# Weights of the later transform points prepared on GpSimd instead of VectorE

**Profile.** The page is one execution under the profiler, slowest core; times in us unless marked ns, Lnnn a source line. Parts: engine busy times, 40 slices in busy tenths (PEclk is TensorE's granted clock), DMA queues, the critical chain, the costliest instruction groups (busy, mean ns, idle before and its releaser), DMA issues.

```text
span 1501.3 us, 50141 instructions
## 1 busy us (share of the span) xinstructions
PE 1439.6 (96%) x21648; PEld 1372.5 (91%) x21648; DVE 1373.4 (91%) x2804; ACT 912.7 (61%) x1538; POOL 93.5 (6%) x133
## 2 busy tenths in 40 slices
PE   1499999999999999999999999999999999999998
PEld 0399999999999999999999999999999999999997
DVE  7988989989898998989999898998989899898995
ACT  6275573846648385673947658485674947658332
POOL 1010010101001010010101001010000101001000
PEclk9999999999999999999999999999999999999999
DMA  6454738547385654838556374745728456474442
GB/s 184 124 147 119 223 108 232 141 146 210 77 241 132 188 153 127 229 89 247 138 163 181 95 226 128 216 134 139 226 72 259 132 166 170 116 218 116 132 108 90
DMA packets 85086, 238.00 MB, mean 159 GB/s; under 512 B 14720, under 2 KB 14848, under 8 KB 78720
## 3 DMA queue, kind: packets, MB, share of 16 engines
q1 hardware_dynamic: 84864, 234.79, 55.9%
HBM read 79.17 MB, written 77.07 MB: 104 GB/s over the span
## 4 chain that ended last, share of the span: by engine, by line
PE 83%; DVE 7%; ACT 4%; DMA 2%; issue 2%; SPq 1%; POOL 1%; ACTq 0%; DVEq 0%; POOLq 0%
PE ps L367 83%; ACT unread L432 1%; DVE va L668 1%; DMA xt<-x 1%; ACT unread L416 1%; DMA out<-xt 1%; DVE xt L703 1%; DVE diff L633 1%; DVE vr L668 1%; DVE v L657 1%; ACT va L485 0%; DVE rest L677 0%; DVE v L659 0%; DVE v L655 0%; ACT unsummed L439 0%
## 5 line engine op out<-in xcount | busy, mean ns | idle before, releaser
L367 PE MATMUL ps<-va,ua 128*128 128x227 f16 (+3 forms) x13824 | 1088.5, 250 | 18.2 <-DVE va L668 14.0
L367 PEld LDWEIGHTS ps<-va,ua 128*128 128x128 f16 (+1 forms) x13824 | 883.9, 104 | 79.2 <-issue 36.6
L497 ACT ACTIVATE prod<-ps,unscale 128x448 f32<-128x448 f32 (+1 forms) x576 | 325.4, 581 | 353.0 <-PE ps L367 351.0
L367 PE MATMUL ps<-st,ur 128*128 128x227 f16 (+3 forms) x4608 | 486.5, 249 | 0.0
L367 PEld LDWEIGHTS ps<-st,ur 128*128 128x128 f16 (+1 forms) x4608 | 315.3, 103 | 1.9
L367 PE MATMUL ps<-st,ul 128*128 128x227 f16 (+3 forms) x1536 | 288.7, 249 | 0.0
L367 PE MATMUL ps<-st,us 128*128 128x227 f16 (+3 forms) x1536 | 287.9, 249 | 0.0
L668 DVE SCALAR_TENSOR_TENSOR va<-v,rstd,va 128x1008 f16<-128x1008 f32 (+1 forms) x128 | 185.1, 1446 | 87.6 <-ACT va L485 87.5
L485 ACT ACTIVATE va<-v,rstd 128x1008 f16<-128x1008 f32 (+1 forms) x128 | 162.8, 1271 | 120.4 <-DVE v L661 120.4
L703 DVE SCALAR_TENSOR_TENSOR xt<-part,biases,xt 128x896 f32<-128x896 f32 (+1 forms) x192 | 199.1, 1037 | 0.1
L633 DVE TENSOR_TENSOR diff<-xt 128x896 f32<-128x896 f32 (+1 forms) x192 | 186.9, 974 | 0.2
(11 more groups left out here) (74 smaller groups left out, 646.8 us busy)
## 6 DMA issues: line engine op xcount, KB each, us to landing
xt<-x SPq DMA_DIRECT2D x32, 1232.0 KB, 8.9
st<-vr SPq DMA_DIRECT2D x192, 171.1 KB, 3.2
out<-xt SPq DMA_DIRECT2D x64, 448.0 KB, 4.8
st<-vr SPq DMA_DIRECT2D x192, 128.4 KB, 3.0
out<-xt SPq DMA_DIRECT2D x64, 336.0 KB, 4.0
xt<-x SPq DMA_DIRECT2D x32, 616.0 KB, 12.8
out<-xt SPq DMA_DIRECT2D x64, 224.0 KB, 3.0
st<-vr SPq DMA_DIRECT2D x64, 171.0 KB, 3.8
```

Source lines behind the costliest of these rows:

```text
L367: mm = nc.tensor.matmul(ps[at, CHAINS * t + chain, 0:n * WP - 1], lhs, tile_of(i, which, kx), start=(stage == 0 and i_term == 0), stop=(i_ ...
L497: nc.scalar.mul(prod[:, t, stage, :, 0:n * W].rearrange("p b (t c) -> p b t c", c=W), sums[:, :, :, 0:W], unscale[:, c:c + 1])\
```

**Timings so far.**

- Time, median of 3 runs (lowest, highest): 1505.88 us (1503.08, 1507.93)
- The profiled execution: its time, its span: 1503.09 us, 1501.3 us
- PE busy: 1439.6 us (96%)
- DVE busy: 1373.4 us (91%)
- ACT busy: 912.7 us (61%)
- POOL busy: 93.5 us (6%)
- PE busy in 0 to 50, 50 to 60, 60 to 70 us of the span: 4.20, 5.27, 5.82 us
- PE busy in 70 to 200, 200 to 1501 us: 130.0, 1294.4 us
- granted TensorE clock, whole span: 0.999
- a 576-element operation of DVE on the weights (lines 752 to 758), most often: 0.75 to 0.76 us

**Reference program.**

```python
# x: (32, 192, 56, 56) float32; weight: (192, 192 * 9); bias: (192,)
def _gn(v, G=32, eps=1e-5):
    g = v.reshape(B_, G, C_ // G, H_, W_)
    m = jnp.mean(g, axis=(2, 3, 4), keepdims=True)
    s = jnp.var(g, axis=(2, 3, 4), keepdims=True)
    return ((g - m) / jnp.sqrt(s + eps)).reshape(v.shape)
...
    xp = jnp.pad(x, ((0, 0), (0, 0), (1, 1), (1, 1)))
    patches = jnp.stack([xp[:, :, i:i + 56, j:j + 56] for i in range(3) for j in range(3)], axis=2)
    out = jnp.einsum('bkl,ok->bol', patches.reshape(32, 192 * 9, 56 * 56), weight) + bias[None, :, None]
...
    x = x + _L0_conv_ref(_gn(x), L0_conv_weight, L0_conv_bias)
```

**Modification.** The weight steps named in the diff are done by GpSimd: for points three and four the planes and both halves of the rest channels and the stacked copies; for the last two points everything. GpSimd scales the planes in place first, then takes the high half as a copy and the low half as a difference. VectorE keeps points one and two and the first 128 channels of points three and four. TensorE and SyncE wait on the new semaphore. GpSimd's own steps are linked by a semaphore, one after the other. The split of the first mean stands ahead of this work, and the split of the first spread between its second and third operation.

```diff
--- before.py
+++ after.py
@@ -183,6 +183,9 @@
         columns_ready = sem("columns_ready")
         weights_summed = sem("weights_summed")
         weights_ready = sem("weights_ready")
+        planes_ready = sem("planes_ready")
+        weights_pool = sem("weights_pool")
+        late_weights_ready = sem("late_weights_ready")
         summed = sem("summed")
         moments_out = sem("moments_out")
         mats_ready = sem("mats_ready")
@@ -289,7 +292,8 @@
                     sp.sem_inc(y_stored[par][t], CREDIT)
             sp.wait_ge(low_ready[R], 1)
             stack(0, 0)
-            sp.wait_ge(weights_ready, STAGES)
+            sp.wait_ge(weights_ready, STAGES - 1)
+            sp.wait_ge(late_weights_ready, STAGES - 1)
 
             def body(m, first=False, last=False):
                 for par in (0, 1):
@@ -397,7 +401,9 @@
                             if (j, stage, t) == (2, 2, A) and not last:
                                 average(n + 1, 1)
                             if k == 0 and t == A:
-                                pe.wait_ge(weights_ready, stage + 1)
+                                pe.wait_ge(weights_ready, min(stage, 1) + 1)
+                                if stage:
+                                    pe.wait_ge(late_weights_ready, stage)
                             pe.wait_ge(copied[t], STAGES * k + stage + 1)
                             stage_of_products(stage, t, j)
 
@@ -589,8 +595,55 @@
 
             pool.wait_ge(const_loaded, 64)
             nc.gpsimd.tensor_copy(mats[:], wide_mats[:]).then_inc(mats_ready, 1)
-            for p in range(PAIRS):
-                pool.wait_ge(summed, SUMS * p + (7 if p else 9))
+            weight_steps = [0]
+
+            def link(ins):
+
+                weight_steps[0] += 1
+                ins.then_inc(weights_pool, 1)
+                pool.wait_ge(weights_pool, weight_steps[0])
+
+            def scale(c, stage):
+                _, _, planes, f = u_parts(c, stage)
+                link(nc.gpsimd.tensor_scalar(planes, planes, f, None, ALU.mult))
+
+            def high_low(c, stage):
+                high_, low_, planes, _ = u_parts(c, stage)
+                link(nc.gpsimd.tensor_copy(high_, planes))
+                link(nc.gpsimd.tensor_tensor(low_, planes, high_, ALU.subtract))
+
+            def stack_weights(stage):
+                slots = slice(2 * stage, 2 * stage + 2)
+                for i in (0, 1):
+                    mine = slice(i * REST, (i + 1) * REST)
+                    link(nc.gpsimd.tensor_copy(us[mine, slots], low_rest[mine, slots, i]))
+                link(nc.gpsimd.tensor_copy(ul[:, slots], low_rest[:, slots, KX - 1]))
+                pool.sem_inc(late_weights_ready, 1)
+
+            def rest_planes():
+
+                g1 = wc[1][:, 1].rearrange("p k o -> p (k o)")
+                plus1, plus2, minus1, minus2 = (u[1][:, s] for s in range(4))
+                for to, from_, times in ((minus1, plus1, 2.0), (minus2, plus2, -2.0)):
+                    link(nc.gpsimd.tensor_scalar(to, g1, times, None, ALU.mult))
+                    link(nc.gpsimd.tensor_tensor(to, to, from_, ALU.add))
+
+            pool.wait_ge(summed, 9)
+            split(0, 0, split_mean)
+            pool.wait_ge(planes_ready, 1)
+            scale(0, 2)
+            scale(1, 2)
+            pool.wait_ge(spread_ready, 1)
+            split(0, 1, split_spread)
+            rest_planes()
+            scale(1, 1)
+            high_low(1, 1)
+            stack_weights(1)
+            high_low(0, 2)
+            high_low(1, 2)
+            stack_weights(2)
+            for p in range(1, PAIRS):
+                pool.wait_ge(summed, SUMS * p + 7)
                 split(p, 0, split_mean)
                 pool.wait_ge(spread_ready, p + 1)
                 split(p, 1, split_spread)
@@ -778,10 +831,10 @@
                 planes(c, 0)
                 high_weights(c, 0)
                 low_weights(c, 0)
+            dve.sem_inc(planes_ready, 1)
             stack_weights(0)
-            for c in (0, 1):
-                planes(c, 1)
-                high_weights(c, 1)
+            planes(0, 1)
+            high_weights(0, 1)
 
             dve.wait_ge(const_loaded, 64)
             dve.wait_ge(mean_ready, 1)
@@ -793,15 +846,8 @@
                     for step in (1, 2, 3, 4):
                         inverse(0, step)
                     low_weights(0, 1)
-                elif t == A:
-                    low_weights(1, 1)
-                else:
-                    stack_weights(1)
+                    dve.sem_inc(weights_ready, 1)
                 low(0, t, 0, 0)
-            for c in (0, 1):
-                high_weights(c, 2)
-                low_weights(c, 2)
-            stack_weights(2)
 
             differences(1, R, 0, 1)
             quads(1, R, 0, 1)
```

**After the run.** Change in run time: +0.97%.

| | before | after |
|---|---|---|
| Time, median of 6 runs (lowest, highest) | 1505.49 us (1503.08, 1507.93) | 1519.61 us (1517.40, 1524.59) |
| Ratio (95% interval) | | 1.0097 (1.0079 to 1.0115) |
| TensorE's first matmul (step 0, part A) | 52.89 us | 70.49 us |
| TensorE's stage 1 starts | 69.29 us | 85.19 us |
| TensorE's stage 2 starts | 79.38 us | 93.64 us |

The change made the kernel slower by 14 us. All of it is there when TensorE begins stage 2 of step 0, 14.3 us later than before. The profiled execution of after is the slowest of its six (1524.59 us); after 200 us it has 13.2 us of TensorE idle time where before has 6.9, and the median run, 5.0 us faster, cannot have all of that excess; so only its first 100 us are read here.

The account below looks back on a forecast made before the run. TensorE was taken to bound the kernel at 96% of the span. GpSimd's work adds 13 us to VectorE's chain, less 4.2 us for the closed wait: 9 us, taken as 8, giving 1514 us, range 1502 to 1523 us.

Parts of the forecast that it names:

- TensorE sets the time, and what moves its first steady stretch moves the end: Whole kernel: TensorE bounds it at 96% of the span, with nearly all its idle time in the first 70 us.
- The gain: the wait of 4.18 us ahead of stage 1 closes: Step 0: without VectorE's 5.3 us weight block after the last transform, TensorE's 4.18 us wait for a transform's copy should close.
- The two engines take turns, operation by operation: Start-up: VectorE and GpSimd each wait until the other's operation is over; a cast of 512 elements itself takes about 0.47 us.
- GpSimd's work is 18 us: Moved weight work: 10,400 one-input elements at 0.92 ns and 4,600 two-input at twice that, 18 us of GpSimd.
- How much of it reaches the chain: 13 us: VectorE's chain to the first products: of 18 us, 3 fall into waits for ScalarE, 2 are covered, 13 lengthen it.
- 2 us of planes: Ahead of the first transform: rest-channel planes, 2.25 us, leave VectorE and cover 2 us of GpSimd's work.
- The other side: the engines overlap and 1502 us are left: Start-up: engines overlap, late weights come in time, only the closed wait is left, 1502 us; chance of faster 0.12.

**Why the prediction was right, and which terms were too small.**

It forecast 1514 us, slower, by a lock between two engines (each waits until the other's operation is over); 1519.6 us were measured, slower, by that lock. The main cause of the outcome: GpSimd's weight work reads SBUF and holds up VectorE's two-input operations, and its copies too, for most of its length, on the chain that ends in TensorE's first products; VectorE's operations there took 21.1 us more than before. With the late weights made by neither engine the kernel took 1498.5 us, with them on GpSimd 1519.6 us, and the kernel before with work of the same kind and size on GpSimd beside it 1527.0 us against 1504.9 us, though nothing used that work.

**TensorE sets the time, and what moves its first steady stretch moves the end.** Right. Stage 2 of the first step began 14.3 us later and the kernel took 14.1 us more; over seven changed kernels the two agreed within 1.5 us.

**The gain: the wait of 4.18 us ahead of stage 1 closes.** Right, though the wait was for something else than was said: not for the copy of a transform, but for ScalarE's copy of the sums of stage 0, which stood in ScalarE's queue behind the high half of the first data of step 1. From the end of the last transform of step 0 to stage 2 it took 20.1 us before and 15.9 us after (77.79 to 93.64 us), 4.2 us less. It came in two pieces: stage 1 began 7.4 us behind the transform instead of 10.0, and ran at the full clock. Before the change, TensorE had been idle for 4.18 us ahead of it, and from about 70 us on matmuls of stage 1 ran at the lower of the two levels (1.2 of 2.4 GHz), nine in 1.92 us instead of 1.05 us; the granted clock from 70 to 80 us was 0.83. After the change it was matmuls of stage 0 that ran at the lower level (nine in 1.92 us from 79.53 us), which took a part of the gain in stage 0 and left the rest.

**The two engines take turns, operation by operation.** Right for the large operations, and the step that carried the forecast. It was read from one cast of 512 elements and from subtractions of four elements that ended with VectorE's operation. After the change an operation of 0.62 us took 2.78 us beside a GpSimd subtraction of 3.08 us. With fills, which only write, in place of the work the same operations kept 0.62 us and 1.09 us, and the kernel lost 2.0 us. Two limits showed. VectorE's copies have one input and were held as well, by reads and by fills. And GpSimd's scalings of 576 elements, 1.65 us long, held VectorE for about 0.5 us only (a VectorE operation of 1.35 us beside one kept its length). The Trainium skill, page "SBUF — State Buffer", section "Who interferes with whom", says that a VectorE instruction with two SBUF inputs contends with a GpSimd instruction that reads SBUF and not with one that only writes it, and that VectorE's 2-port modes, which copies can enter, contend with GpSimd. The trace agrees with the first, as the fills left the two-input operations alone. It fits the second, as they stretched a copy of VectorE from 0.26 us to 1.10 us; no row shows in which mode that copy ran.

**GpSimd's work is 18 us.** This term was mis-sized, by 11 us, and it is the main reason why the forecast was short. It priced every operation with one input like the cast, 0.92 ns an element, and those with two at twice that. The cast and the subtraction came out near that, 1.14 us and 2.38 us for 1152 elements, 1.0 and 2.1 ns. The scaling by a constant, float32 to float32, did not: 3.1 us, 2.7 ns an element (3.12 us while VectorE was idle). The change has 4,608 elements of that form, which makes 12.4 us where 4.2 us were reckoned. Summed by these lengths, an estimate (9.3 us for three large scalings, about 3 for two small ones, 3 for two additions, 3.4 for three casts, 7.1 for three subtractions, and about 3 for six copies) the work is some 29 us. Without the three large scalings the kernel took 1512.3 us instead of 1519.6 us. The Trainium skill, page "GPSIMD Engine Reference", section "3.1 Elementwise — side-by-side cycle accounting", has 2.6 cycles an element for a two-input operation, at 1.2 GHz an estimate of 2.5 us for 1152; the 2.38 us measured agree.

**How much of it reaches the chain: 13 us.** Measured were 18.5 us, the end of the last transform of step 0 moving from 59.28 to 77.79 us. VectorE's operations up to there took 21.1 us more than before, it had 4.4 us less work of its own, and it waited 1.4 us more for ScalarE. The forecast counted 2 us of planes as work taken off; a low half and a set of copies, 2.1 us more, went as well. With 18.5 us in place of 13, the same sum, less 4.2 us, is 14.3 us or 1520 us. So the forecast let 5 us of 18 miss the chain, and in fact some 10 us of 29 missed it. About 8 us lengthened no operation of VectorE: they fell into its waits for ScalarE, or into the part of a small scaling in which VectorE was not held (how they divide was not measured). The rest is the work taken off, less the longer waits. The two errors have opposite signs, and that they left a miss of only 5.6 us (1 us of it because 8 us were taken where the sum gave 9) is in part luck.

**The other side: the engines overlap and 1502 us are left.** This was the time with neither engine doing the work, 1498.5 us, set somewhat high. What would have brought it about is work on GpSimd that VectorE does not feel. The nearest to that in these runs were fills, which only write: 22.3 us of them cost 2.0 us.

**What to carry to other kernels.**

Before work is moved to GpSimd to relieve VectorE, look whether VectorE runs two-input operations on SBUF at that time: if it does, as here, most of the reading work on GpSimd is not beside it but in front of it, at GpSimd's price, and what leaves one chain comes back on the same one (some 29 us of such work lengthened VectorE's operations by 21 us). The lengths of tiny GpSimd operations in an existing trace tell it: if they end when VectorE's operation ends, as one of 1.33 us on four elements did before the change, the engines take turns. Price each form of operation from a row of that form, as a scaling took 2.7 times a cast of the same size.

**What the runs showed that was not expected.**

GpSimd's `tensor_scalar` multiplication by a constant, float32 to float32, took 3.1 us for 1152 elements, longer than a two-input subtraction (2.38 us), nearly three times a cast to float16 (1.14 us) and a fill (17.80 us for sixteen, 1.11 us). The Trainium skill, page "GPSIMD Engine Reference", section "4.1 Engine selection", has one-input operations on GpSimd at roughly line rate; the cast agrees, the scaling does not, and the measurement decides.

VectorE's copies of 384 float16 elements were held up by fills that read nothing, 1.10 us instead of 0.26 us, and so was one of its scalings from float32 to float16 (1.12 us instead of 0.76 us), while its two-input operations beside such fills were not.

A GpSimd scaling of 576 elements held VectorE for about 0.5 us of its 1.65 us, while casts, subtractions and scalings of 1152 elements held it to within 0.5 us of their end (worked out from where the VectorE operation beside them ended and its length by itself).

An operation of GpSimd on four elements was nearly all waiting for VectorE's current operation. With the spread split beside short operations of VectorE (0.35 us each), its last two operations took 0.23 us each; in the kernel before, beside `diff` of 1.09 us and `quad` of 0.62 us, they took 1.05 and 0.47 us.
